# Output projection in two parts, and the last outputs turned ahead of the input projection

**Profile.** One profiled execution on the slowest core, in us unless ns is written; L12 is line 12 of the kernel. 1 busy time (PEld: TensorE's weight loads), 2 busy tenths in 40 slices (PEclk: granted clock), 3 DMA queues, 4 the chain that ended last, 5 costly groups with the idle time before them and its releaser, 6 DMA issues.

```text
span 1348.8 us, 31346 instructions
## 1 busy us (share of the span) xinstructions
PE 1284.5 (95%) x7602; PEld 1037.0 (77%) x7602; DVE 783.0 (58%) x1537; ACT 632.5 (47%) x1723; POOL 670.8 (50%) x718
## 2 busy tenths in 40 slices
PE   3879999999999999999999999999999999999898
PEld 2658887887888878888787788888887888887765
DVE  7746555566666555565766555557666555665422
ACT  4434554445455444445565444445554444444311
POOL 3454545466555454565455445555455556555400
PEclk9889999999999999999999999999999999999999
DMA  7865666686766666676776566666876665555511
GB/s 231 261 182 154 179 181 175 169 225 172 208 208 168 173 170 169 183 203 177 207 208 175 170 171 182 160 194 165 232 215 174 171 182 157 159 156 151 150 39 63
DMA packets 361775, 238.44 MB, mean 177 GB/s; under 512 B 309793, under 2 KB 314529, under 8 KB 356290
## 3 DMA queue, kind: packets, MB, share of 16 engines
q1 hardware_dynamic: 258336, 149.86, 38.6%
q0 software_dynamic: 24832, 67.27, 17.1%
q10 hardware_dynamic: 78530, 20.62, 6.8%
HBM read 220.79 MB, written 14.68 MB: 175 GB/s over the span
## 4 chain that ended last, share of the span: by engine, by line
PE 77%; DVE 6%; issue 5%; ACTq 4%; DMA 3%; ACT 3%; POOL 1%; SPq 1%; DVEq 0%; POOLq 0%
PE psum L1065 21%; PE psum L1080 14%; PE psum L1050 9%; PE psum L1015 4%; PE psum L1016 4%; PE psum L1122 4%; PE psum L1017 4%; ACTq L536 4%; PE psum L1124 4%; PE psum L1123 4%; PE psum L1082 2%; PE psum L1167 2%; DVE oT_lo_sb L921 1%; DMA wq_in_sb<-wq 1%; PE psum L1134 1%
## 5 line engine op out<-in xcount | busy, mean ns | idle before, releaser
L411 POOL DMA_INDIRECT vv_sb<-v,rows_now_sb x512 | 550.8, 1076 | 228.2 <-issue 123.7
L834 DVE CUSTOM_DVE_ANT_0 sc_sb<-psum,mask_sb 128x544 f32<-128x544 f32 x256 | 184.8, 722 | 313.1 <-PE psum L1082 299.6
L558 ACT COPY pT_sb<-psum 128x640 f32<-128x640 f32 x256 | 176.9, 691 | 323.9 <-PE psum L1050 179.5
L1080 PE MATMUL psum<-kT_sb,qT_sb 128*128 128x512 f32 x512 | 264.8, 599 | 14.8 <-DVE bias_sb L834 7.1
L1065 PE MATMUL psum<-vv_sb,pT_sb 128*128 128x128 f32 x2048 | 277.0, 278 | 1.8 <-ACT pT_sb L558 1.8
L1065 PEld LDWEIGHTS psum<-vv_sb,pT_sb 128*128 128x128 f32 x2048 | 249.9, 192 | 6.9 <-DVE o_nat_sb L932 3.7
L546 ACT ACTIVATE probs_sb<-sc_sb,bias_sb 128x544 f32<-128x544 f32 x256 | 193.0, 754 | 102.1 <-DVE bias_sb L834 102.1
L1082 PEld LDWEIGHTS psum<-kT_new_sb,qT_sb 128*128 128x128 f32 x512 | 97.8, 191 | 123.9 <-issue 123.9
L1050 PE MATMUL psum<-ident_sb,probs_sb 128*128 128x128 f32 x1280 | 190.5, 280 | 0.8 <-ACT probs_sb L546 0.6
L393 POOL TENSOR_SCALAR varr_sb<-ssq_sb 128x10 f32<-128x10 f32 x32 | 7.0, 220 | 342.2 <-ACT qrope_sb L500 342.0
L1015 PE MATMUL psum<-w_hi_sb,x_hi_sb 128*128 128x512 f32 x384 | 159.7, 416 | 15.9 <-DVE w_lo_sb L673 15.9
(11 more groups left out here) (128 smaller groups left out, 1696.0 us busy)
## 6 DMA issues: line engine op xcount, KB each, us to landing
kT_sb<-kT SPq DMA_DIRECT2D x1552, 32.0 KB
wq_in_sb<-wq SPq DMA_DIRECT2D x32, 1024.0 KB
kT_sb<-kT ACTq DMA_DIRECT2D x496, 32.0 KB
x_in_sb<-xT SPq DMA_DIRECT2D x32, 256.0 KB
vv_sb<-v,rows_now_sb POOLq DMA_INDIRECT x512
acc_sb<-stream SPq DMA_DIRECT2D x32, 256.0 KB
stage_sb<-wo SPq DMA_DIRECT2D x8, 1024.0 KB, 5.1
stream<-acc_sb SPq DMA_DIRECT2D x32, 256.0 KB, 3.2
```

Source lines behind the costliest of these rows:

```text
L411: po.indirect_dma_start(out=vv[:, b, c, :], out_offset=None, in_=t["v"], in_offset=bass.IndirectOffsetOnAxis(ap=rows_now[:, b, c:c + 1], a ...
L558: nc.scalar.copy(pT[:, j % 2, :], psum[:, 512 * PT:512 * PT + PCOLS]).then_inc(s["pt_sb"], 1)
L834: nc.vector.tensor_tensor_reduce(out=sc[:, i % 2, :], in0=psum[:, 512 * SC:512 * SC + KEYS], in1=mask[:, i // GH % 2, :], scale=-SCALE, sc ...
L1080: mm(bank(SC).rearrange("p (j k) -> p j k", j=NPP), qT[:, h, b, :], kT[:, b, :, PSIZE * h:PSIZE * (h + 1)], start=True, stop=True)
```

**Timings so far.**

| | before |
|---|---|
| time, median of 3 runs | 1348.92 us (1348.27 to 1351.1) |
| the profiled execution, its own time | 1350.62 us |
| its span in the trace | 1348.8 us |
| TensorE busy | 1284.5 us (95%) |
| VectorE busy | 783.0 us (58%) |
| ScalarE busy | 632.5 us (47%) |
| GpSimd busy | 670.8 us (50%) |
| granted TensorE clock, mean | 0.99 |

**Task.**

```python
q = rope(rmsnorm(x @ Wq.T)); k = rope(rmsnorm(x @ Wk.T)); v = x @ Wv.T
k_all = concat([k_cache[block_table], k]); v_all = concat([v_cache[block_table], v])
scores = where(valid, q @ k_all.T * SCALE, -1e30)
o = softmax(scores) @ v_all
x = x + o.reshape(bsz, seqlen, HQ * D) @ Wo.T
```

**Modification.** The output projection of a round (eight heads) is cut in two: heads 0 to 3 in turn 1 of the next round, heads 4 to 7 in its turn 4, and VectorE's addition moves from turn 2 to turn 5. In turn 0 TensorE transposes the last four outputs ahead of the first third of the input projection, and VectorE scales them ahead of the mask of the next round's first scores. SyncE stores and loads the residual stream later in its order; while round 0 runs it issues the keys of the second sequence ahead of output weights and deltas.

```diff
-            def load_round(m, i, kg, ki, store=True, load=True, first=(), early=(), late=(), new=None):
+            def load_round(m, i, kg, ki, store=True, load=True, first=(), early=(), late=(), new=None, ready=False):
...
-                if store:
-                    store_stream(m - 3, i + (TILES - 3))
+                if ready:
+                    load_keys(m - 1, kg, ki, 1)
                 for load_part, g, part in early:
                     load_part(g, part)
                 if new is None:
                     load_deltas(m - 1)
-                for b in range(1, 2) if kg is not None else ():
-                    load_keys(m - 1, kg, ki, b)
+                if not ready:
+                    load_keys(m - 1, kg, ki, 1)
+                load_rope(m, i)
+                if store:
+                    store_stream(m - 3, i + (TILES - 3))
                 if load:
                     load_stream(m - 2, i + (TILES - 2))
-                load_rope(m, i)
...
-            load_round(2, 2, 0, 1, store=False, load=False, early=((load_output_weights, 0, 1),))
+            load_round(2, 2, 0, 1, store=False, load=False, early=((load_output_weights, 0, 1),), ready=True)
...
-                    if i == 2 and not first:
+                    if i == 5 and not first:
                         add_output(n - 1)
...
                     take_queries(n + 1)
+                outputs(n, 1)
+                if not last:
                     masked(n + 1, 0)
-                outputs(n, 1)
...
-                    if i == 1 and not first:
-                        output_projection(n - 1)
-                    if i in (0, 2, 3) and not last:
-
-                        project(n + 1, max(0, i - 1))
+                    if i in (1, 4) and not first:
+                        output_projection(n - 1, i // 4)
                     if i == 0 and not first:
                         outputs(n - 1, 1)
+                    if i in (0, 2, 3) and not last:
+
+                        project(n + 1, max(0, i - 1))
...
-            def output_projection(n):
+            def output_projection(n, half):
...
-                for h in range(QH):
+                for h in range(REP * half, REP * (half + 1)):
...
-                ins.then_inc(s["wo_psum"], 1)
+                if half:
+                    ins.then_inc(s["wo_psum"], 1)
...
-            output_projection(ROUNDS - 1)
+            output_projection(ROUNDS - 1, 0)
+            output_projection(ROUNDS - 1, 1)
```

More of the change, by code:

```diff
@@ L1100, in round_ @@
                         scores(n + 1, 0)
-                    if i == 1 and not first:
-                        output_projection(n - 1)
+                    if i in (1, 4) and not first:
+                        output_projection(n - 1, i // 4)
+                    if i == 0 and not first:
+                        outputs(n - 1, 1)
                     if i in (0, 2, 3) and not last:
                         project(n + 1, max(0, i - 1))
-                    if i == 0 and not first:
-                        outputs(n - 1, 1)
                     if i == 6:
```

**Predicted.** The prediction took TensorE, its matmuls almost without a gap, to bound the rounds. It summed 1348.9 - 5 + 35 + 18 = 1397 us, then took a little less, 1393 us, with a range of 1364 to 1410.

**Outcome.** Run time went up by 5.7%.

The kernel became slower: 1427.16 us (median of 4 runs, 1422.3 to 1429.87) against 1349.35 us before (1348.27 to 1351.1 in the same comparison), a ratio of 1.0571 with a 95% interval of 1.0555 to 1.0586. The profiled execution took 1422.3 us, and its span in the trace is 1420.2 us, 71.4 us longer than the 1348.8 us of before.

A forecast was written before the change was run, and what follows sets the result against it.

The forecast's parts named there:

- ScalarE in turn 1: Turn 1, after the half projection's scores: transposes wait about 1.2 us for exponentials in some 30 rounds, 35 us.
- VectorE in turn 5: The addition now precedes the scaled outputs, which had no slack: TensorE waits about 0.6 us more a round, 18 us.
- Low parts of the outputs: Projection's 14.1 us wait for low parts hardly shrinks: ScalarE splits the last outputs only after four DMA issues.
- one round's spacing stands for all: Costs read from one round were applied to some 30; for this the 1397 us sum was lowered to 1393.
- The gain of 5 us: Second batch's keys, issued ahead of the second output weights, give back 5 of the scores' single 6.6 us wait.
- the two steady waits: Per-round waits for exponentials (about 1.2 us, 35 us in all) and for scaled outputs (about 0.6 us, 18 us).
- The other outcome that it named: ScalarE's chain moves up over 1 us, largely covering both new waits: about 1333 us; chance of faster 0.11.

**Why the prediction was right in direction and short in size.**

**Cause.** The kernel lost 77.8 us because the projection was cut in two. With the projection whole again in turn 1, its addition back in turn 2 and all else as changed, the kernel took 1349.67 us, ratio 0.9997 (0.9981 to 1.0013) to before. The split took four heads of matmuls (2.8 us) out of turn 1, where they covered work of ScalarE and VectorE that stands ahead of the next matmuls; in turn 4, where they went, there was nothing to cover. It also put off the addition, which needs all eight heads, from turn 2 to turn 5, where it stands ahead of the scaled outputs and where a store, with the last round's keys behind it, waits for it.

The traces show 71.4 us of the loss, as the profiled execution after the change was the fastest of its four. They are taken apart here into the start (up to the third round's mark), 17 ordinary rounds, the twelve rounds around the three changes of head group, in which weights are split too, and the end (from the last round on).

**ScalarE in turn 1: right, and somewhat too large.** The prediction said that TensorE would wait 1.2 us in each of some 30 rounds for exponentials behind six key issues, 35 us in all. The trace shows 26.8 us in 27 waits, 0.9 to 1.0 us in most rounds. With these key issues moved behind the exponentials the wait fell to 1.9 us, ordinary rounds from 39.88 to 38.79 us, and the kernel took 1402.3 us instead of 1427.2.

**VectorE in turn 5: right, and a little too large.** It said that the addition ahead of the scaled outputs would cost 0.6 us a round, 18 us in all. The values waited 14.9 us in 30 rounds, 0.5 us each; with the addition behind the outputs ordinary rounds became 0.56 us shorter and the kernel took 1415.3 us. With both remedies, the last round's keys issued earlier and the weight splits moved to turn 2, ordinary rounds came to 38.23 us, before 38.21.

**Low parts of the outputs: right.** It said that turning the outputs earlier would not make the low parts earlier, as ScalarE still issues four transfers ahead of them. In one ordinary round of each trace the outputs are turned 5.17 us after the round's mark before and 2.45 us after it now, but VectorE starts the low parts 6.76 us after the mark in both. The projection waits 0.2 us for them after and about 0.3 us before.

**The step that failed: one round's spacing stands for all.** The sum took the cost of an ordinary round, 1.2 and 0.6 us, for some 30 rounds, and then a little less, 1393 us. Ordinary rounds lost 1.67 us, close to the 1.8 us used. But the twelve rounds at the three changes of head group lost 35.6 us, where 12 times 1.67 us make 20.0. That is 15.6 us that the sum did not have. In six of these rounds turn 1 also splits weights on ScalarE and VectorE; with 2.8 us less of matmuls over it, the next mask came up to 2.8 us too late, and the scores' wait for the mask in the twelve rounds grew from 3.0 to 12.6 us. In two others the exponentials came about 3 us too late instead of 1; with the key issues moved behind them these two fell from 43.3 and 44.0 us to 39.7 and 40.1 us. In three of the eight rounds TensorE's clock fell to its lower level for some microseconds behind such a wait (granted clock 0.62 in a stretch of 4.5 us). How much of the 15.6 us each of these made up was not measured apart. A remedy for the late masks is not shown: with these splits moved to turn 2 the scores' wait fell, but the input projection waited 9.6 us for the split weights and the kernel took 1430.3 us; with all four remedies together it took 1381.7 us, and the twelve rounds still 27.6 us more than before the change.

**A term left out: the last round's keys.** SyncE stores the residual stream after the addition, and ahead of the last round 48 key transfers, 28 us of issues, stand behind that store. The addition moved from turn 2 to turn 5, so keys came late, TensorE waited 7.7 us for them, and the end of the kernel grew by 9.5 us. With keys issued ahead of the store the end took 107.0 us, before the change 107.9, and the kernel 1416.9 us. The prediction did not look at who waits for the addition.

**The gain of 5 us: wrong.** Keys issued ahead of the second output weights took away the old wait of 6.6 us. But 16 more key issues now stand ahead of these weights, which SyncE asked for at 79.85 us instead of 74.45, and the first projection waits 8.7 us for low parts that VectorE makes after the weights, where it had waited 2.15 us. The start became 2.2 us shorter in this trace; two other kernels with the same program in the start took 1.9 and 2.3 us longer there than before. So a gain of 5 us is seen in none, and whether the start gained at all is not shown.

**The sum, then.** The start -2.2, ordinary rounds +28.5, group changes +35.6, the end +9.5 make the 71.4 us of the traces. The forecast of 44 us had the two steady waits, 48.4 us over 29 rounds at 1.67, and lacked 15.6 + 9.5 us. The other outcome that it named, that ScalarE's chain would move up with the earlier outputs, did not happen: its split of the outputs still started as soon as its four issues let it.

**What to carry to other kernels.**

Matmuls between two dependent steps are cover for other engines. Before moving some, ask at their old place what ends under them, in every kind of round (with weight splits, first and last), and not in one round alone. If an operation moves later, list everything that waits for it, DMA queues too: a store that waits holds every load issued behind it. A wait removed by reordering a queue comes back at whatever now stands later in it.

**What the runs showed of the hardware that was not expected.**

Issuing transfers from ScalarE is not free for its other work: six issues of 32 KB keys held its program for 2.89 us, 0.48 us each, and moving them behind the exponentials was worth 1.1 us in every ordinary round. The Trainium skill ("DMA: Bandwidth & Descriptors", section "Issuing engines are not separate DMA queues") calls the sequencer's time to start a transfer usually small beside the transfer itself; here 0.48 us an issue stands against 2.13 us from the start of the last of SyncE's 48 issues to the landing of its key, so a single issue is the smaller part, but 48 in a row take 28.05 us.

A wait of TensorE can cost more than its length. At a change of head group one of 2.19 us was followed by scores that took 1.91 us instead of 1.02, at a granted clock of 0.62. In the last round a wait of 4.67 us for keys was followed by scores of 2.07 us. Not every wait does this: over the four rounds around the first change of head group, with waits of 2.8 and 3.0 us, the granted clock stayed 1.00.
